# Attention with an adjacency mask and routed experts: the order of two pieces of work within each head group

## The diff under test

In each iteration m, TensorE issues the transposes of group m ahead of the scores of group m+2, and VectorE the adjacency product of group m ahead of the maximum of group m+2. ScalarE, GpSimd, the DMAs, all waits and their values, and all buffers are as before.

```diff
@@ VectorE, body(b, i, par), for m in range(GR) @@
                     G = b * GR + m
-                    if m + 2 < GR and has(b, 0, NB) or m + 2 >= GR and has(b, 1, NB):
-
-                        dve.wait_ge(s_s, G + 3)
-                        v.tensor_reduce(nmax[:, (m + 2) % 4, :], psS[:, m % 2, :].rearrange("p (j k) -> p j k", j=2),
-                                        AX.X, ALU.max, negate=True).then_inc(s_max, 1)
-
                     if m == 0 and end:
...
                                         adjT[:, par, :, qc * P:(qc + 1) * P].unsqueeze(1)
                                         .broadcast_to([P, 2, NC, P]), ALU.mult).then_inc(s_mul, 1)
+
+                    if m + 2 < GR and has(b, 0, NB) or m + 2 >= GR and has(b, 1, NB):
+
+                        dve.wait_ge(s_s, G + 3)
+                        v.tensor_reduce(nmax[:, (m + 2) % 4, :], psS[:, m % 2, :].rearrange("p (j k) -> p j k", j=2),
+                                        AX.X, ALU.max, negate=True).then_inc(s_max, 1)
 
                     if m == 0 and end:
@@ TensorE, body(b, i, par), for m in range(GR) @@
                     if isinstance(b, int) and b == 0 and m == 0:
                         pe.wait_ge(s_late, 1)
+                    if has(b, 0, NB):
+                        transposes(b, m)
                     if m + 2 < GR and has(b, 0, NB):
                         scores(b, i, par, 0, m + 2, b * GR + (m + 2))
                     if m + 2 >= GR and has(b, 1, NB):
                         scores(b, i, par, 1, m + 2 - GR, b * GR + (m + 2))
-                    if has(b, 0, NB):
-                        transposes(b, m)
                     if m == 0 and has(b, -1, NB):
```

## The computation

```python
x = x + gnn(layernorm(x), adj)
x = x + ffn(layernorm(x))            # 8 experts, the best 2 of each row, hidden size 512

def gnn(node_state, adjacency):
    q, k, v = (split_heads(node_state @ W.T) for W in (Wq, Wk, Wv))
    scores = einsum('bhqd,bhkd->bhqk', q, k) / sqrt(16) + log(adjacency + 1e-6)[:, None]
    out = einsum('bhqk,bhkd->bhqd', softmax(scores), v)
    return merge_heads(out) @ Wo.T + bo
```

## The kernel as it stood

| what | value |
|---|---|
| time, median of 3 runs | 876.1 us (876.04 to 877.03) |
| profiled execution, its own time | 874.8 us |
| span of that execution | 872.8 us |
| PE busy | 755.7 us (87%) |
| DVE busy | 652.9 us (75%) |
| ACT busy | 523.9 us (60%) |
| L754 maximum | x256, 683 ns each, idle before 49.3 us |
| L789 adjacency product | x256, 677 ns each, idle before 0.2 us |
| chain that ended last | PE 60%, DVE 14%, issue 10%, DMA 6%, ACT 4% |

### One profiled run, no edit

How to read it: one execution, slowest core, us unless ns; L and a number is a source line. 1 busy time by engine, 2 the same in 40 slices (tenths; PEclk the granted TensorE clock), 3 DMA queues, 4 the chain that set the end, 5 groups by cost and what they waited for, 6 DMA issues and landing times.

```text
span 872.8 us, 27839 instructions
## 1 busy us (share of the span) xinstructions
PE 755.7 (87%) x7101; PEld 602.8 (69%) x7102; DVE 652.9 (75%) x2095; ACT 523.9 (60%) x1310; POOL 488.1 (56%) x702
## 2 busy tenths in 40 slices
PE   3799989898989898989899769999999999999900
PEld 1577777777777777777777647777777777777700
DVE  1689899999999999999989655666666666666655
ACT  3678888888888888888888433333333333333300
POOL 5547777777777777777774624344444444434410
PEclk9999999999999999999999969999999999999965
DMA  2876746464545464646465122212122122222179
GB/s 77 192 187 171 188 105 148 106 147 110 143 112 141 109 144 114 139 112 141 116 158 159 35 59 56 60 55 60 55 58 57 55 60 58 57 56 59 46 256 333
DMA packets 106526, 98.03 MB, mean 112 GB/s; under 512 B 12408, under 2 KB 93952, under 8 KB 106496
## 3 DMA queue, kind: packets, MB, share of 16 engines
q1 hardware_dynamic: 88880, 75.22, 33.3%
q0 software_dynamic: 8592, 17.98, 7.6%
q10 hardware_dynamic: 9024, 4.46, 1.7%
HBM read 62.34 MB, written 35.27 MB: 112 GB/s over the span
## 4 chain that ended last, share of the span: by engine, by line
PE 60%; DVE 14%; issue 10%; DMA 6%; ACT 4%; POOL 2%; DVEq 1%; SPq 1%; ACTq 0%; POOLq 0%
PE psS L1116 12%; PE psO L973 7%; PE psQ L1133 6%; PE psT L1124 6%; PE psR L1133 6%; DVE pT L789 4%; PE psT L958 4%; PE psQ L1016 4%; PE psS L949 4%; DMA w1T<-slot_results 3%; ACT ex L614 3%; PE psR L1023 2%; DMA slot_results<-w_raw,yi 2%; DVE onehot L824 2%; PE psR L1052 2%
## 5 line engine op out<-in xcount | busy, mean ns | idle before, releaser
L614 ACT ACTIVATE ex<-psS,nmax 128x256 f32<-128x256 f32 x512 | 215.0, 472 | 59.8 <-DVE nmax L754 53.3
L596 POOL DMA_INDIRECT slot_results<-w_raw,yi x136 | 131.5, 967 | 195.4 <-DVE w_raw L917 189.1
L754 DVE TENSOR_REDUCE nmax<-psS 128x2 f32<-128x512 f32 x256 | 174.9, 683 | 49.3 <-PE psS L949 48.9
L789 DVE TENSOR_TENSOR pT<-psT,adjT 128x512 f32<-128x512 f32 x256 | 173.4, 677 | 0.2 <-PE psT L958 0.2
L556 POOL DMA_INDIRECT routed_rows<-rows,posi x128 | 127.2, 994 | 72.0 <-DVE posi L797 39.7
L709 ACT ACTIVATE w_raw<-psT 128x512 f32<-128x512 f32 x136 | 81.2, 597 | 140.2 <-PE psT L1124 140.2
L958 PE MATMUL psT<-ident,ex 128*128 128x128 f32 x1024 | 154.2, 272 | 0.0
L902 DVE TENSOR_TENSOR w_raw<-psS,b_bc 128x512 f32<-128x512 f32 x136 | 94.1, 692 | 67.1 <-PE psS L1116 65.2
L1116 PE MATMUL psS<-w1T,w_raw 128*128 x272 | 140.7, 599 | 0.0
L958 PEld LDWEIGHTS psT<-ident,ex 128*128 128x128 f32 x1024 | 120.2, 141 | 3.6
L1124 PEld LDWEIGHTS psT<-ident,w_raw 128*128 128x128 f32 x544 | 67.9, 141 | 72.7 <-issue 69.0
(11 more groups left out here) (143 smaller groups left out, 1276.2 us busy)
## 6 DMA issues: line engine op xcount, KB each, us to landing
qk_parts<-parts SPq DMA_DIRECT2D x32, 384.0 KB, 2.7
w_raw<-routed_rows SPq DMA_DIRECT2D x136, 65.0 KB, 1.8
adj_in<-in_adj SPq DMA_DIRECT2D x32, 256.0 KB, 4.0
w1T<-slot_results SPq DMA_DIRECT2D x16, 512.0 KB, 6.5
qp<-qk_parts SPq DMA_DIRECT2D x32, 192.0 KB
kp<-qk_parts SPq DMA_DIRECT2D x32, 192.0 KB
xin<-in_x SPq DMA_DIRECT2D x32, 128.0 KB, 3.9
qp<-qk_parts SPq DMA_DIRECT2D x32, 128.0 KB
```

The lines of the kernel that those rows point to most:

```text
L596: g.indirect_dma_start(ys, bass.IndirectOffsetOnAxis(ap=yi[:, v:v + 1], axis=0), yw[:, v, :], None).then_inc(f_sc[v], DMA)
L614: ins = s.activation(ex[:, m % 2, j * N:(j + 1) * N], psS[:, m % 2, j * N:(j + 1) * N], ACT.Exp, bias=nmax[:, m % 4, j:j + 1])
L754: v.tensor_reduce(nmax[:, (m + 2) % 4, :], psS[:, m % 2, :].rearrange("p (j k) -> p j k", j=2), AX.X, ALU.max, negate=True).then_inc(s_max, 1)
L789: v.tensor_tensor(pT[:, m % 4, :].rearrange("p (j c q) -> p j c q", j=2, c=NC), psT[:, m % 2, :].rearrange("p (j c q) -> p j c q", j=2, c=NC),
```

## Measured

The edit cost 14.1% of the run time.

| what | before | after |
|---|---|---|
| time, median of 4 runs | 876.07 us | 999.56 us (997.28 to 1001.95) |
| ratio | 1 | 1.141 (95% interval 1.138 to 1.144) |
| profiled execution, its time and span | 874.8, 872.8 us | 999.2, 997.1 us |
| PE busy | 755.7 us | 823.2 us |
| first product of the expert stage starts | 515.4 us | 638.3 us |

The kernel is 123.5 us slower. Nearly all of it is lost in the attention stage: the expert stage begins 122.9 us later, and from its first product to its last (826.8 and 951.0 us) it takes 311.4 and 312.7 us. In the changed kernel line 791 is the maximum, 783 the adjacency product, 768 the layernorm statistics and 774 the denominator of the gate.

The account below looks back on a forecast made before the run. Bound: the attention path exp(2), xT copy, projection, products, exp(2), 14.5 us a batch. Terms +0.22, +0.75 and -0.2 gave +0.77 us; less 0.33, +0.44 us a batch, +12.5 us over 28 or 29 batches: 888.5 us, range 877 to 900.

Parts of the forecast that it names:

- The direction: slower: Whole kernel: chance 0.77 of slower by over 0.2%, 0.08 within 0.2%, 0.15 faster by over 0.2%.
- +12.5 us: Whole kernel: attention stage loses +0.44 us a batch, times 28 or 29 batches; expert stage unchanged.
- +0.75 us: VectorE, start of max(4) to end of max(1): mul(7) and two small operations now come before max(1), +0.75 us.
- +0.22 us: TensorE behind the projection: VectorE must await transposes, 0.44 us, where scores, 0.22 us, were enough; +0.22 us.
- +0.77 us a batch: Path exp(2), xT copy, projection, products, back to exp(2): added cost per batch before anything is given back.
- +0.44 us after what it gives back: Net loss per attention batch: +0.77 us of cost less 0.33 us of shrinking VectorE waits.
- -0.2 us: ScalarE behind max(1) to exp(2): 2.0 us holding about 1.8 us of work, so -0.2 us.
- -0.33 us: VectorE's waits per batch: half of the time that can shrink is taken as given back.
- the 0.64 us: VectorE's waits behind the projection and ahead of the reciprocal: 0.64 us a batch that can shrink.

## Review

### Why the prediction was wrong

The main cause of the 123.5 us is VectorE's new order. It puts the newer maximum behind the older product and behind whatever small operation stands ahead of that product. ScalarE does the newer exp first in each iteration and its small copies behind it, and some of those small VectorE operations wait for just these copies or outputs. Late maximum, late exp, late copy, late VectorE, next maximum later still. The new order on VectorE alone took 1021.1 us, with a granted clock of 0.89 in the stage; on TensorE alone 906.4, with a clock of 1.00; before, 876.1.

- *The direction: slower.* Right, but +12.5 us was forecast and +123.5 us measured, far outside 877 to 900 us. The range followed one sum and held nothing for waits that the old trace didn't show. (The maximum at 232.69 us, once called a first group's, is that of group 4; the batch length read from it stands.)
- *"+0.75 us" for the product of group 7 and two small operations ahead of it is all that the new order adds on VectorE, from its first operation behind the projection to the end of the maximum of group 1.* This step failed. That stretch took 9.96 us in the batch read before and 13.16 us in one batch of the changed kernel: +3.2 us. The step priced the small operations by their durations, as if VectorE ran straight through them. In the changed kernel the layernorm statistics wait 1.15 us a batch for ScalarE's copy of x behind the exp of group 7, and the denominator 0.86 us for egap, a small exp of the gate, behind the exp of group 0: 2.0 of the 2.45 us by which the stretch is over the forecast. Before, these waits were near zero. With these operations moved behind the product and the maximum, in kernels that keep TensorE busy with repeated work so that the clock stays full, the time went from 968.5 to 916.8 us: 51.7 us, the largest part. The old kernel had the warning, not as a wait but as an order: both the copy and egap stand behind an exp on ScalarE, and both readers stand ahead of a product on VectorE.
- *TensorE's durations stay what they were.* An assumption that wasn't even stated, and it failed. TensorE's waits grew to 1.24 and 1.10 us, some 2 us apart, and in the second the granted clock fell to 0.50 (1.2 GHz); the projection went from 1.13 to 2.08 us and the transposes behind it from 0.44 to 0.85. From the start of the projection to VectorE's first operation behind it, 2.97 us went by where it had been 1.39: +1.58 us in that batch, where +0.22 us was forecast for the order alone. With redundant work put in these waits the clock stayed at 1.00 and the kernel took 968.5 us instead of 999.6: 31.1 us. The kernel before, with waits of at most 0.7 us at this place, had a clock of 1.00 in the stage. The Trainium skill, page "TensorE: Matmul & The Clock Gate", section "A second HAM failure mode: psum-queue depth-cycling", tells of a kernel that cycles through PSUM banks and in which frequent short idle times between groups of matmuls make the clock swing between its two levels; the trace agrees as to short idle times, with waits of 1.24 and 1.10 us around the fall shown here.
- *The path from the exp of group 2 through the xT copy and the projection to the product, +0.77 us a batch, +0.44 us after what it gives back.* The path was right and the size was off. With the clock kept full by repeated work and the small operations moved, the kernel took 916.8 us, so that 40.7 us are left, 1.3 us for each of 31 batches. With ScalarE's xT copy put ahead of that exp as well, and without the repeated work, the kernel took 892.2 us, and VectorE's longest wait for transposes fell from 1.4 to 0.4 us. The -0.2 us in this sum, for slack ahead of the exp of group 2, did not come: in the changed kernel that stretch took 2.0 us as before, and the exp of group 2 waited 0.39 us of it for its maximum. What the last 16 us are was not separated; some of it may be small waits that the moved operations bring themselves (VectorE waits 3.6 us for its own statistics between 60 and 480 us, and not at all in the kernel before).
- *"-0.33 us" a batch given back.* (Half of the 0.64 us is 0.32.) The waits for scores did fall, from 49.3 to 17.0 us over the kernel. But the product, which had waited 0.2 us, now waits 80.5 us: a wait changed its place, it didn't come back as time.
- *The transposes ahead of the scores cost +0.22 us a batch.* Too small where they stand alone: with TensorE's order changed and nothing else, the loss is 30.1 us, about 1.0 us a batch. The maximum then waits for scores in 161 places between 60 and 480 us where it was 86, and so not only behind the projection. With VectorE's new order the same swap wins 21.6 us (1021.1 to 999.6), probably as the product then needs the transposes first. The two halves of the change are not to be added.

### What to carry to other kernels

Where several engines run fixed lists against each other, price a move by what stands behind the moved operation in every other engine's list, and by whether the engine that was moved waits for that; a small operation with a wait on it can cost more than a big one without: here 0.48 us of statistics brought a wait of 1.15 us. Work of the newer stage is the head start of a pipeline: taking it later shortens the distance between stages everywhere, and an operation that takes 0.15 us, like the denominator here, can then stop an engine for 0.86 us. If a change makes TensorE wait longer, allow for its next work at the slower clock as well, and read the granted clock to see whether it came: here it did with waits of about 1.2 and 1.1 us in every batch, and did not in the kernel with repeated work, whose three longest waits a batch reached 1.1, 0.8 and 0.6 us.

### What the runs showed of the hardware

The clock fell with no wait of TensorE much over a microsecond: in the changed kernel it was 0.88 on average from 60 to 571 us. In the batch shown TensorE waited 1.24 us and, about 2 us later, 1.10 us, the clock fell in the second wait, and it then stayed at 0.50 through the next 5.6 us, of which TensorE was busy for 5.58. More work made the kernel faster: about 0.9 us of repeated value projections and 0.57 us of repeated values products a batch gave 31.1 us back. In the kernel with the small operations moved and no repeated work, the clock fell only in some batches (0.91 in three of the twelve stretches of 20 us from 60 to 300 us, 1.00 in the others); in one of them a wait of 1.53 us stood ahead of the projection, which then took 2.07 us. A wait of that kind alone did not decide it: with repeated work as well, the longest wait ahead of the projection was still 1.3 us, and the clock was 1.00 from 60 to 500 us.
